# Five attention steps of the next layer among the last MLP products, one output bank for the MLP, and the maximum ahead of the squares' sums

**Trace summary.** How to read it: one execution, slowest core, us unless ns; L and a number is a source line. 1 busy time by engine, 2 the same in 40 slices (tenths; PEclk the granted TensorE clock), 3 DMA queues, 4 the chain that set the end, 5 groups by cost and what they waited for, 6 DMA issues and landing times.

```text
span 4447.7 us, 138701 instructions
## 1 busy us (share of the span) xinstructions
PE 3986.8 (90%) x49504; PEld 3146.8 (71%) x49504; DVE 3672.2 (83%) x8896; ACT 3560.3 (80%) x11591; POOL 3379.8 (76%) x2461
## 2 busy tenths in 40 slices
PE   7998885999979999889999889999899998899997
PEld 5666664777767777667777667777677776677776
DVE  7998887888868888778888778888688887788886
ACT  6888984888948888748888568888388887588884
POOL 4544447999939999759999579998499996699993
PEclk9999997999999999989999989999899999899999
DMA  3000000000010000010000000000100000000001
GB/s 80 0 0 1 0 0 15 5 0 0 1 39 4 2 0 0 7 33 3 2 0 0 20 21 5 0 0 2 37 4 2 0 0 12 14 6 0 0 0 34
DMA packets 81158, 39.29 MB, mean 9 GB/s; under 512 B 60085, under 2 KB 73267, under 8 KB 80947
## 3 DMA queue, kind: packets, MB, share of 16 engines
q1 hardware_dynamic: 80946, 36.56, 3.2%
HBM read 21.92 MB, written 2.10 MB: 5 GB/s over the span
## 4 chain that ended last, share of the span: by engine, by line
DVE 34%; PE 28%; ACT 22%; issue 12%; POOL 2%; DVEq 1%; DMA 0%; SPq 0%; ACTq 0%; POOLq 0%
ACT pair L966 13%; PE bank L749 6%; PE bank L679 6%; DVE top L1360 5%; DVE prob L1378 5%; PE bank L672 5%; DVE by_cos L1328 5%; ACT prob_t L983 4%; DVE norm L1343 4%; PE pair L823 4%; PE bank L771 4%; DVE by_sin L1336 3%; DVE top L1286 3%; DVE qk_parts L1261 2%; DVE ctx_all L1427 2%
## 5 line engine op out<-in xcount | busy, mean ns | idle before, releaser
L1081 POOL TENSOR_TENSOR rnorm<-norm2g,neg_half 128x16 f32<-128x16 f32 x384 | 1115.5, 2905 | 237.0 <-DVE norm2g L1353 236.5
L1073 POOL TENSOR_TENSOR rotated<-by_cos,by_sin 128x512 f32<-128x512 f32 x768 | 980.8, 1277 | 178.7 <-DVE by_sin L1336 175.1
L966 ACT ACTIVATE pair<-pair,top 128x128 f32<-128x128 f32 x3072 | 1044.0, 340 | 84.7 <-DVE top L1360 51.1
L1093 POOL TENSOR_TENSOR rotated<-rotated,rnorm 128x512 f32<-128x512 f32 x768 | 784.9, 1043 | 0.5
L1328 DVE TENSOR_TENSOR by_cos<-bank,rot_cos 128x512 f32<-128x512 f32 x768 | 531.2, 692 | 276.1 <-PE bank L679 274.1
L679 PE MATMUL bank<-wqkv_high,xt_high 128*128 128x512 f32 (+1 forms) x1536 | 663.1, 432 | 34.1 <-ACT squares L957 34.1
L749 PE MATMUL bank<-prob_t,vout 128*32 128x128 f32 x12288 | 499.2, 280 | 201.8 <-ACT prob_t L983 181.7
L977 ACT ACTIVATE vout<-bank 128x512 f32<-128x512 f32 (+1 forms) x810 | 465.5, 575 | 238.6 <-PE bank L749 230.6
L966 ACT ACTIVATION_READ_ACCUMULATOR pair<-pair,top 128x1 f32 x3072 | 628.6, 205 | 0.0
L1378 DVE TENSOR_TENSOR prob<-pair,rsum 128x512 f32<-128x512 f32 x768 | 531.1, 692 | 41.1
L957 ACT ACTIVATE squares<-bank 128x512 f32<-128x512 f32 x768 | 466.1, 607 | 107.9 <-DVE by_sin L1336 96.0
(11 more groups left out here) (144 smaller groups left out, 8637.8 us busy)
## 6 DMA issues: line engine op xcount, KB each, us to landing
wqkv_sb<-in_L_ffn_Wqkv_dram SPq DMA_DIRECT2D x36, 256.0 KB, 4.1
ctx_all<-y SPq DMA_DIRECT2D x48, 128.0 KB
ctx_all<-y SPq DMA_DIRECT2D x48, 127.0 KB
wo_sb<-in_L_ffn_Wo_dram SPq DMA_DIRECT2D x48, 64.0 KB, 2.1
out_dram<-y SPq DMA_DIRECT2D x8, 256.0 KB, 3.5
w_sb<-in_L_ffn_W_dram SPq DMA_DIRECT2D x6, 341.0 KB, 3.1
w_sb<-in_L_ffn_W_dram SPq DMA_DIRECT2D x12, 64.0 KB
cst<-in_constants_dram SPq DMA_DIRECT2D x1, 582.0 KB, 3.5
```

What stands on the lines that cost most here:

```text
L966: last = nc.scalar.activation(at, at, ACT.Exp, bias=top[jl % 2][:, h:h + 1], accum_out=psum_raw[jl % 2][:, h:h + 1])
L1073: nc.gpsimd.tensor_tensor(rotated[j % 4][:, :, :, :], by_cos[j % 2][:, :, :, :], by_sin[j % 2][:, :, :, :], ALU.add).then_inc(c_rot, 1)
L1081: nc.gpsimd.tensor_tensor(rnorm[slot][:, :, :].rearrange("t g n -> t (g n)"), norm2g[slot][:, :, :].rearrange("t g n -> t (g n)"), neg_hal ...
L1093: nc.gpsimd.tensor_tensor(at, at, rnorm[slot][:, i, :].unsqueeze(2).to_broadcast([P, 2 * HG, DH]), ALU.mult).then_inc(c_unit, 1)
```

**Old kernel.**

| what | before |
|---|---|
| median of 3 runs | 4446.3 us (4444.8 to 4446.31) |
| the profiled execution, its own time | 4449.52 us |
| its span in the profile | 4447.7 us |
| PE busy | 3986.8 us (90%) |
| DVE busy | 3672.2 us (83%) |
| ACT busy | 3560.3 us (80%) |
| POOL busy | 3379.8 us (76%) |
| by_cos, by_sin, norm on DVE, mean of one | 692, 681, 679 ns |
| squares on ACT; rotated (sum), rnorm, rotated (scaled) on POOL, mean of one | 607; 1277, 2905, 1043 ns |

**Task.**

```python
for i in range(6):
    x = attn_layer(shift_tokens(x), Wqkv[i], q_scale[i], k_scale[i], Wo[i]) + x
    x = ffn_layer(shift_tokens(x), ln_g[i], ln_b[i], W1[i], b1[i], W2[i], b2[i]) + x

def attn_layer(x, Wqkv, qs, ksc, Wo):            # 16 heads of 64
    q, k, v = split(x @ Wqkv)
    q, k = l2norm(q) * qs, l2norm(k) * ksc
    q, k = rotary(q), rotary(k)
    out = local_attention(q, k, v)               # causal, 32 keys back, softmax
    return out @ Wo

def ffn_layer(x, g, bln, W1, b1, W2, b2):
    xn = (x - mean) / sqrt(var + 1e-5) * g + bln
    a, gate = split(xn @ W1 + b1)                # 2 x 341 columns
    return a * gelu(gate) @ W2 + b2
```

**Modification.**

- The first five attention steps (`FILL`) of layer l+1 are issued before the loop over the layers goes round, between the last down and up products of the MLP of layer l. The first two sequences only need the first quad of `y` done, and get a PSUM bank of their own (bank 7) for their turned input; the wait for all quads stands behind the five steps. Layer 0 starts with five such steps of its own; the last layer's body is issued again outside the loop.
- The MLP's down product uses one PSUM bank (6) instead of two in turn, and waits for the addition of the quad before. `hidden` moves from `by_cos`, `by_sin` and `rotated` to `qk_t` and two of `vout`.
- On VectorE each attention step takes the scores' maximum before the sums of squares instead of behind them; an MLP step adds the output to `y` between the first and the second `hidden` instead of at its end.
- The six splits of the first layer's `wqkv` on GpSimd stand before the wait for the end of block B instead of behind it.

```diff
+FILL = 5
...
-        hidden = [flat(b) for b in by_cos + by_sin + rotated[0:2]]
+        hidden = qk_t + vout[5:7]
...
-        out_ps = (bank[7], bank[6])
+        mlp_out_ps = bank[6]
+        first_ps = bank[7]
...
-            for it in range(2):
-                for j in range(STEPS):
-                    step(layer, it, j)
+            for n in range(FILL, 2 * STEPS):
+                step(layer, n // STEPS, n % STEPS)
...
-        def mlp(eng, step, layer):
-
             with eng.Fori(2, NQ // 2) as it:
                 for j in range(2):
-                    step(layer, it, j)
-            for j in range(4):
-                step(layer, NQ // 2 + j // 2, j % 2)
+                    mlp_step(layer, it, j)
+
+        def layers(eng, first, body):
+
+            first()
+            with eng.Fori(0, DEPTH - 1) as layer:
+                body(layer, False)
+            body(DEPTH - 1, True)
 
         def here(it, j, lag):
             return in_range(it, j, lag, (GROUPS, STEPS))
+
+        def opening(b):
+
+            return isinstance(b, int) and b < 2
+
+        def input_ps(b):
+            return first_ps[:, b * P:(b + 1) * P] if opening(b) else acc_ps[:, P:2 * P]
...
                         pe.wait_ge(c_yadd, (layer + 1) * NB)
-                    if has(it * 2 + j - 5):
-
-                        pe.wait_ge(s_y_done, m - 1 + NQ)
+                    if has(it * 2 + j - 4):
+
+                        pe.wait_ge(s_f_b2, m)
                     for b in range(QUAD):
                         for k, (a, n) in enumerate(HB):
-                            last = nc.tensor.matmul(out_ps[(j + 1) % 2][:, b * P:(b + 1) * P], hidden[3 * ((j + 1) % 2) + k][0:n, b * P:(b + 1) * P],
+                            last = nc.tensor.matmul(mlp_out_ps[:, b * P:(b + 1) * P], hidden[3 * ((j + 1) % 2) + k][0:n, b * P:(b + 1) * P],
                                                     w2_sb[0:n, k * P:(k + 1) * P], start=(k == 0), stop=(k == 2))
...
-            with pe.Fori(0, DEPTH) as layer:
-
-                pe.wait_ge(s_y_done, (layer + 1) * NQ)
+
+            def mlp_step(layer, it, j):
+                mlp_turn(layer, it, j)
+                mlp_up(layer, it, j)
+                mlp_down(layer, it, j)
+
+            def begin(layer):
                 for b in range(2):
                     win_input(layer, b, b)
+
+            def second_inputs(layer):
+                pe.wait_ge(s_y_done, (layer + 1) * NQ)
+                win_turn_next(layer, 0, 3)
+
+            def first():
+                begin(0)
+                for j in range(FILL):
+                    win_products(0, 0, j)
+                second_inputs(0)
+
+            def body(layer, last):
                 windowed(pe, win_step, layer, mlp_step)
-                mlp(pe, mlp_step, layer)
+                if not last:
+                    pe.wait_ge(c_vout, (layer + 1) * VOUTS)
+                    begin(layer + 1)
+                mlp_turn(layer, 4, 0)
+                mlp_up(layer, 4, 0)
+                if not last:
+                    pe.wait_ge(s_f_xt, (layer + 1) * NQ)
+                    win_products(layer + 1, 0, 0)
+                mlp_down(layer, 4, 0)
+                if not last:
+                    win_products(layer + 1, 0, 1)
+                mlp_up(layer, 4, 1)
+                if not last:
+                    win_products(layer + 1, 0, 2)
+                mlp_down(layer, 4, 1)
+                if not last:
+                    win_products(layer + 1, 0, 3)
+                mlp_down(layer, 5, 0)
+                if not last:
+                    win_products(layer + 1, 0, 4)
+                    second_inputs(layer + 1)
+
+            layers(pe, first, body)
...
+            def begin(layer):
                 for b in range(2):
                     win_input(layer, b, b)
+
+            def first():
+                begin(0)
+                for j in range(FILL):
+                    win_copies(0, 0, j)
+                win_copy_next(0, 0, 3)
+
+            def body(layer, last):
+                act.wait_ge(s_layer_set, layer + 1)
                 windowed(act, win_step, layer, mlp_step)
-                mlp(act, mlp_step, layer)
+                if not last:
+                    begin(layer + 1)
+                mlp_copy(layer, 4, 0)
+                mlp_gelu(layer, 4, 0)
+                if not last:
+                    win_copies(layer + 1, 0, 0)
+                    win_copies(layer + 1, 0, 1)
+                mlp_gelu(layer, 4, 1)
+                if not last:
+                    nc.scalar.activation(exp_of_one[:, :], one[:, :], ACT.Exp)
+                    for j in range(2, FILL):
+                        win_copies(layer + 1, 0, j)
+                    win_copy_next(layer + 1, 0, 3)
+
+            layers(act, first, body)
...
-            def windowed_layer(layer, last):
-
-                pool.wait_ge(s_y_done, (layer + 1) * NQ)
-                now = lambda layer, it, j: mlp_step(layer, it, j, last)
-                windowed(pool, win_step, layer, now)
-                mlp(pool, now, layer)
+            def first():
+                for j in range(FILL):
+                    win_step(0, 0, j)
+
+            def body(layer, last):
+                windowed(pool, win_step, layer, lambda layer, it, j: mlp_step(layer, it, j, last))
+                mlp_step(layer, 4, 0, last)
+                if not last:
+                    for j in range(FILL):
+                        win_step(layer + 1, 0, j)
 
             for phase in (A, B):
                 prepare(phase, 0, 0)
                 attention(pool, step, phase)
+            for c in range(CHUNKS):
+                split_chunk(0, c)
             pool.wait_ge(s_added, 2 * NB)
             for b in shifted:
                 pool.memset(b[0:1, :, DH:P], 0.0).then_inc(s_zero_row, 1)
-            for c in range(CHUNKS):
-                split_chunk(0, c)
             with pool.Fori(0, NQ // 2) as q2:
                 for j in range(2):
                     pool.wait_ge(s_y_var, q2 * 2 + j + 1)
                     nc.gpsimd.tensor_tensor(rstd[j][:, :], var[j][:, :], neg_half[:, 0:QUAD], ALU.pow).then_inc(s_y_rstd, 1)
             pool.wait_ge(s_table_in, 16 * 11)
             set_sines(0)
-            with pool.Fori(0, DEPTH - 1) as layer:
-                windowed_layer(layer, False)
-            windowed_layer(DEPTH - 1, True)
+            layers(pool, first, body)
...
 
                 if has(b - 2):
                     dve.wait_ge(c_xturn, layer * NB + b - 1)
+                if isinstance(b, int) and b <= 2:
+                    dve.wait_ge(s_y_done, layer * NQ + 1)
                 nc.vector.tensor_reduce(tok[slot][:, :], seq(y, b).unsqueeze(2), AX_X, ALU.add).then_inc(c_tok, 1)
...
@@ -1389,16 +1478,42 @@
                 win_sin(layer, it, j)
                 win_recip(layer, it, j)
                 win_scale(layer, it, j)
+                win_max(layer, it, j)
                 win_norms(layer, it, j)
-                win_max(layer, it, j)
                 win_clamp(layer, it, j)
...
+            def mlp_take(layer, it, j):
+                if here_q(it, j, 4):
+                    m = layer * NQ + it * 2 + j - 4
+                    dve.wait_ge(s_f_w2, m + 1)
+                    dst = seq(y, (it * 2 + j - 4) * QUAD, QUAD)
+                    nc.vector.tensor_tensor(dst, dst, mlp_out_ps[:, :], ALU.add).then_inc(s_f_b2, 1)
...
+            def mlp_step(layer, it, j):
+                mlp_stats(layer, it, j)
+                mlp_hidden(layer, it, j, 0)
+                mlp_take(layer, it, j)
+                mlp_hidden(layer, it, j, 1)
+                mlp_hidden(layer, it, j, 2)
+                mlp_normalise(layer, it, j)
+                mlp_bias(layer, it, j)
+
+            def toks(layer):
+                for b in range(2):
+                    win_tok(layer, b, b)
+
+            def splits(layer):
+                for b in range(2):
+                    win_split(layer, b, b)
+
+            def win_rotations(layer, j):
+                win_cos(layer, 0, j)
+                win_sin(layer, 0, j)
+
+            def win_squares(layer, j):
+                win_norms(layer, 0, j)
+                win_clamp(layer, 0, j)
+
+            def first():
+                toks(0)
+                splits(0)
+                for j in range(FILL):
+                    win_rotations(0, j)
+                    win_squares(0, j)
+                    win_tok_next(0, 0, j)
+                win_split_next(0, 0, 3)
+
+            def body(layer, last):
+                dve.wait_ge(s_y_done, (layer + 1) * NQ)
+                nc.vector.tensor_scalar(mlp_now[:, :], per_layer[:, :, :].rearrange("p l n -> p (l n)")[:, bass.ds(layer * 8, 8)],
+                                        1.0, None, ALU.mult).then_inc(s_layer_set, 1)
+                windowed(dve, win_step, layer, mlp_step)
+                if last:
+                    finish(layer)
+                else:
```

(120 more changed lines are left out.)

**After the run.** Change in run time: -3.4%.

| what | before | after |
|---|---|---|
| median | 4446.09 us (4 runs) | 4294.2 us (4290.1 to 4295.59, 4 runs) |
| ratio of after to before | | 0.9657, 95% interval 0.9641 to 0.9674 |
| the profiled span | 4447.7 us | 4288.3 us |

What follows compares the result with a forecast made beforehand. Where the change acts, the refilling of an empty pipeline, not an engine, was taken as the bound. Boundaries, splits and swap sum to 65 + 13 + 30 = 108 us, so 4338 us, range 4298 to 4390 us.

Steps and rivals of the forecast that it cites:

- Five boundaries, 13 us each, 65 us: At layer boundaries, five attention steps beside the last MLP products save some 13 of 26.6 us each, 65 us in all.
- The splits of the first weights, 13 us: Before the first layer, 12.7 us of GpSimd splits move into its wait for block B's drain, saving another 13 us.
- The MLP's single bank and earlier addition, under 5 us of cost: In some MLP steps, one output bank and the earlier addition may cost 0.2 us each, under 5 us in all.
- The swap, at most 51.1 us, of which 30: In steady attention steps, the earlier maximum lets ScalarE start exponentials sooner, saving 30 of its 51.1 us wait.
- The strongest way to the other side: Later sums delay GpSimd's powers and transposes: 222 us lost against some 53 won, about 4615 us; chance of slower 0.03.

**Why the prediction was right in its direction and too small.**

The measured time is 4294.2 us; 4338 us had been predicted, with a range of 4298 to 4390 us. The change is 151.9 us faster, and the forecast was 108 us.

**The main cause is the maximum ahead of the sums of squares.** With these two calls on VectorE swapped and nothing else, the kernel before goes from 4448.8 to 4355.6 us, 93.2 us less; with only this undone in the changed kernel, 91.7 us come back. The issue of the next layer's first five steps between the last MLP products is worth 48.3 us (the changed kernel takes 4342.5 us with these steps behind the MLP instead). Together that is 141.5 us. Between the kernel with the swap alone (4355.6 us) and the one with everything but the overlap (4342.5 us) lie the 13.1 us of all the rest, GpSimd's early splits above all (in the trace the first layer's step 5 starts 10.6 us sooner). The three terms make 154.6 us and not 151.9, as the kernel before took 2.7 us more beside these runs than beside the changed kernel.

Step by step:

- *Five boundaries, 13 us each, 65 us.* Right in mechanism and near in size: the stretch from step 127 of a layer to step 5 of the next lost 62.1 us over the five. The prediction gave TensorE some 7 us of the steps' work between the products, and the last down product ends 6.2 to 8.0 us later behind step 127 than before. Step 5's rotation starts 9.3 to 10.3 us behind that product at the four boundaries with a round trip of the loop, and 4.7 us where none stands between (27.7 to 28.6 us before). Two details were off. The round trip did not stay everywhere: in front of the last layer there is none, which the prediction didn't count; that boundary is 4.9 us shorter than the others. And VectorE's rotations, taken as 2 us for a step, are 1.37 us by the table of the profile before (692 and 681 ns). Of the gain, the overlap alone gives 48.3 us by the times; 10.6 us in the trace came without it, 2.0 of them with the swap.
- *The splits of the first weights, 13 us.* Right: step 5 of the first layer starts 11.4 us sooner. In the trace GpSimd does the splits from 655.5 to 669.5 us, most of it while block B drains; before it began at 667.4 us. Its first power behind them starts at 670.0 us in place of 681.4, 11.4 us sooner, so the new opening of that layer adds nothing that can be seen. No run has the early splits alone.
- *The MLP's single bank and earlier addition, under 5 us of cost.* About right, at most a little low: the drain and last MLP, without any of the next layer in them, take 107.5 us in place of 106.6. With the five steps put behind the MLP, the last down product of a layer ends 100.5 us behind step 127, against 99.5 with the swap alone, so about 1 us for a layer. Bank and addition were not tried by themselves.
- *The swap, at most 51.1 us, of which 30.* **This is the step that failed.** It took the idle time of ScalarE that ended with the maximum as a bound for what an earlier maximum can bring, and set aside ScalarE's wait of 230.6 us for the value product as something "the swap doesn't touch". It does. The value product needs the probabilities that the exponentials give, the projection stands behind the value product in TensorE's order, VectorE waits for the projection, and the next maximum stands behind that. One delay goes round this ring and appears as idle time wherever it passes. With the swap alone ScalarE's wait for the maximum fell from 51.1 to 20.1 us, but its wait for the value product fell from 230.6 to 169.5, TensorE's for the probabilities from 181.7 to 72.4, and VectorE's for the projection from 274.1 to 111.8. The mis-sized term is therefore 93.2 us instead of 30.
- *The strongest way to the other side: later sums delay GpSimd's powers and with them the transposes, and the boundaries give only 40 us.* It didn't come. TensorE's wait for GpSimd in front of the transposes of the heads was 2.1 us before and is 3.3 us after, over 3072 of them, and GpSimd's wait for the sums fell from 236.5 to 178.3 us.

What the profile before had offered instead was its chain of waits. The sum of squares held 4% of it, 178 us of the span: an upper bound of what taking it out of the ring can bring. The steady ring went once round in two steps (rounds of 7.78 to 8.79 us in one stretch), with 0.59 us of it the sum. A second bound is TensorE's own work. It was busy for 283.7 of 300 us in steady steps, which is 3.87 us in a step of 4.09, so as an estimate (16.3 us of idle time in 300, over 768 steps of 4.09 us) no order of the calls could gain more than some 170 us in the steady steps. With the swap the step is 3.967 us and TensorE is busy for 293.0 of 300 us, so less than 0.1 us of a step is left to gain without less work on TensorE. Neither bound gives the 93.2 us themselves; that took the run.

That the *length* of the sum was the cost, and not its wait for the squares, is shown by the run that kept the old order and read one square in 64: 97.3 us less, with the same step of 3.967 us. VectorE's load was not the bound either, although VectorE was busy for 83% of the time: the swap takes no work from it. The 418 us less that VectorE has to do with the short sum hardly gain beyond the swap, with TensorE as near to its limit as there.

The Trainium skill, "Perfetto Trace Analysis", section "Optimization Strategies", advises, where TensorE is idle for other engines, to work on the engines that block the critical path. The runs agree as far as the critical path goes: moving 0.59 us of VectorE's work off it in each round gave 93.2 us, and 418 us less of VectorE's work, with the order kept, only 4 us more than that.

**What to carry to other kernels.**

In a pipeline over engines that run in order, read what a piece of work costs from the chain of waits, not from the idle time in front of the one instruction that needs it: a delay that goes round a ring of engines is booked under several releasers. Then find the next limit, which may be another ring or the work of one engine; here a step of 4.09 us held 3.87 us of TensorE's work, and the reordered one came to 3.967. An operation that the loop-carried path doesn't need belongs behind those that it does, on whichever engine both share, and its length matters even where the engine is idle elsewhere in the step.

**What was not expected of the hardware.**

The round trip of the layer loop, 3.55 us of issue time in the chain of waits before, got longer on VectorE. In the changed kernel it stands behind the fifth step, and in front of layer 4 both TensorE and VectorE are still for over 5 us (timeline of after; the last column is the idle time before the instruction):

```profile
3104.86 0.79 PE L692 MATMUL bank<-wqkv_high,xt_high 128*128 128x512 f32 x1 [5.16 <-issue]
...
3105.67 0.17 DVE L1572 TENSOR_SCALAR mlp_now<-per_layer 128x8 f32 x1 [5.25 <-issue]
```

At its four round trips VectorE is still for 4.7 to 5.4 us; before it was for 3.2 to 3.5 us at five. TensorE is still for 4.3 to 5.3 us, and was for 5.0 to 5.4 us before, where part of that was a wait for the last addition to `y`.

In front of the last layer, whose code follows the loop without a jump back, there is no such gap, and that boundary takes 111.3 us from step 127 to step 5; the four others of layers 1 to 4 take 116.2 on average, 4.9 us more. So a boundary with a round trip costs about 4.9 us more than the one without it in this kernel. TensorE's clock is at 0.64 on average in the window from 3098 to 3108.5 us. It falls to 0.50 in the stop and is at 0.50 from 3102 to 3108.5 us. TensorE's first projection behind the stop takes 0.79 us; the same instruction takes 0.48 to 0.50 us in front of the last layer, where the clock is granted in full.

The Trainium skill, "Runtime: NRT & Kernel Launch", section "Instruction fetch mechanics", says that a taken branch to a target outside the window of instructions held on the chip forces a fetch before execution can go on. The trace agrees: its DMA queues show what was moved from 3100 to 3106 us (packets, MB, share of all DMA engines), and two of them carry instructions.

```profile
q1 hardware_dynamic: 888, 1.56, 73.7%
q8 instruction: 2, 0.03, 2.4%
q14 instruction: 3, 0.02, 1.7%
```

From 3694 to 3704 us, where the last layer opens without a jump, no packet of instructions moves. That the engines wait for these packets is not shown. The other queue, with 73.7% of all DMA engines' time, carries the next weights. They may lengthen the stop. With the five steps behind the MLP, the weights arrive before the jump, the DMA engines are 4 to 5% busy in the stop, and VectorE is still for 2.8 to 2.9 us instead of 4.7 to 5.4. But the kernel before stood still for 3.2 us with the DMA engines at 49% and for 3.2 to 3.5 us with them at 81 to 86%. So the weights are not shown to be the cause of the longer stop, and no run moved their load alone.
